# Four half-width sorts without padding, mixed windows passed on, and a loop pipeline one chunk shorter, in a graph attention kernel

## The edit

There are four sets of at most 128 by 512 keys instead of two of 128 by 1024, and only the last gets padding. After a set is sorted, windows of 128 edges that lie in one block are kept, and windows that hold two or more blocks are scattered behind them (indirect DMA to HBM) and sorted again with the next set; every open set thus gives 116 chunks, the last 67, 415 together. The running extremes of the blocks are carried from set to set by small TensorE products. The first set is sorted in the head, the others during the loop, two stages in each chunk. The one-hot's lanes come from a DMA that broadcasts a row of 512 bf16 lanes from HBM to all partitions, no longer from a TensorE product. Descending groups are replaced by mirrored comparisons. Every lead of the loop's pipeline is one chunk less, the freed PSUM bank serves the side work, and the loop is fully unrolled.

```diff
-    W = 1024
+    W = 512
     PIECE = W // 2
     LOCAL = W.bit_length() - 1
     PHASES = LOCAL + P.bit_length() - 1
     RUNS = 2 * (PHASES - LOCAL)
+    UNIT_BITS = UNIT.bit_length() - 1
     PAD_PLACES = NB * (UNIT - 1)
     PROWS = -(-PAD_PLACES // W)
     PC = PROWS * W // P
-    EDGE_ROWS = [P - PROWS, 0]
-    E_A = EDGE_ROWS[0] * W
-    E_B = E - E_A
-    ROWS_B, REST_B = E_B // W, E_B % W
-    EDGE_ROWS[1] = ROWS_B + 1
-    UNITS_A = (E_A + PAD_PLACES) // UNIT
-    NA = UNITS_A // PER
-    NBC = -(-((E_B + PAD_PLACES) // UNIT) // PER)
-    UNITS_B = NBC * PER
...
+    OPEN = 3
+    SETS = OPEN + 1
+    WINDOWS = W * P // UNIT
+    LEFT = NB - 1
+    KEPT = WINDOWS - LEFT
+    NO = KEPT // PER
+    LEFT_ROWS = LEFT * UNIT // W
+    FULL_ROWS = P - LEFT_ROWS
+    FROM = [0] + [W * P + n * FULL_ROWS * W for n in range(OPEN)]
+    E_L = E - FROM[OPEN]
+    ROWS_L, REST_L = E_L // W, E_L % W
+    LEFT_AT = [None] + [FULL_ROWS] * (OPEN - 1) + [ROWS_L + 1]
+    PADS_FROM = LEFT_AT[OPEN] + LEFT_ROWS
+    NL = -(-((E_L + LEFT * UNIT + PAD_PLACES) // UNIT) // PER)
+    NCHS = [NO] * OPEN + [NL]
+    BEGIN = [NO * s for s in range(SETS)]
+    NCH = sum(NCHS)
...
+    PREPARING = 3
+    COUNTING = 6
+    PADDING = 10
+    GAP = 1
+    LANE_RING = 2
+    def run_ends_of(s):
+        step = PREPARING + LOCAL * (LOCAL - 1) // 4 + (COUNTING + PADDING if s == OPEN else 0)
+        ends = []
+        for run in range(RUNS):
+            step += -(-stages_of(run) // 2)
+            ends.append(step - 1)
+            step += GAP
...
+    for s in range(1, SETS):
+        SORTED_AT.append(SORT_FROM[s] + run_ends[s][-1])
+        SORT_FROM.append(SORTED_AT[s] + 14)
...
+    TABLE_BEFORE = [0, 1, 2, 3, 4, 5, 6, 7]
+    TABLE_BEHIND = {1: [8, 9], 3: [10, 11], 5: [12, 13], 6: [14], 7: [15, 16], 8: [17], 9: [18, 19], 10: [20], 11: [21, 22], 12: [23]}
+    TABLE_LAST = [24]
...
+            def read_kept(s):
+                sp.wait_ge(scattered, 64 * (s + 1))
+                sp.dma_start(kept[0:NO, :], sorted_dram[s][0:KEPT, :].rearrange("(n c) e -> n (c e)", c=PER)).then_inc(kept_in[s], 16)
+                sp.dma_start(firsts[0:GROUP, 0, :].bitcast(F32),
+                             sorted_dram[s][0:KEPT, 0:1].rearrange("(g m) e -> m (g e)", m=GROUP), allow_slow_non_contiguous=True).then_inc(firsts_in[s], 16)
+                following = sorted_dram[s][1:KEPT + 1, 0:1].rearrange("(g m) e -> m (g e)", m=GROUP)
+                sp.dma_start(firsts[0:GROUP - 1, 1, :].bitcast(F32), following[0:GROUP - 1, :],
+                             allow_slow_non_contiguous=True).then_inc(firsts_in[s], 16)
+                sp.dma_start(firsts[GROUP - 1:GROUP, 1, 0:GROUPS - 1].bitcast(F32),
+                             following[GROUP - 1:GROUP, 0:GROUPS - 1], allow_slow_non_contiguous=True).then_inc(firsts_in[s], 16)
+            def store_lanes(s):
+                sp.wait_ge(lanes_ready, s + 1)
+                n = NCHS[s]
+                sp.dma_start(lanes_dram[s][0:n * W].rearrange("(n w) -> n w", w=W), lane_rows[0:n, :]).then_inc(lanes_stored[s], 16)
...
+            def lanes_of(k):
+                s, n = place(k)
+                if k >= LANE_RING:
+                    sp.wait_ge(onehotT_ready, k - LANE_RING + 1)
+                if n == 0:
+                    sp.wait_ge(lanes_stored[s], 16)
+                sp.dma_start(lanes_all[:, k % LANE_RING, :],
+                             lanes_dram[s][n * CHUNK:(n + 1) * CHUNK].rearrange("(a e) -> a e", a=1).to_broadcast([P, CHUNK])
+                             ).then_inc(lanes_in[k % LANE_RING], 16)
...
+            def scatter(s):
+                pool.wait_ge(aside_out, aside_no["rows", s])
+                pool.wait_ge(placed, s + 1)
+                pool.nop(nofuse=True)
+                for c in range(PER):
+                    g.indirect_dma_start(
+                        out=sorted_dram[s], out_offset=bass.IndirectOffsetOnAxis(ap=place_i[:, c:c + 1], axis=0),
+                        in_=rows_of[:, c * UNIT:(c + 1) * UNIT], in_offset=None,
+                    ).then_inc(scattered, 16)
...
-            def gather(i, j):
-                k = i * U + j
+            def gather(k):
                 pool.wait_ge(indexed, k + 1)
-                if past(k, U):
+                if k >= U:
                     pool.wait_ge(high_sums_done, k - U + 1)
                 pool.nop(nofuse=True)
                 for c in range(C):
                     g.indirect_dma_start(
-                        out=rows[:, j % U, c, :], out_offset=None, in_=table,
-                        in_offset=bass.IndirectOffsetOnAxis(ap=index[:, j % U, c:c + 1], axis=0),
-                    ).then_inc(gathered[j % U], 16)
-            chunks(pool, gather, U)
+                        out=rows[:, k % U, c, :], out_offset=None, in_=table,
+                        in_offset=bass.IndirectOffsetOnAxis(ap=index[:, k % U, c:c + 1], axis=0),
+                    ).then_inc(gathered[k % U], 16)
+            for k in range(NCH):
+                if k in scatter_at:
+                    scatter(scatter_at[k])
+                gather(k)
...
+            for k in range(3):
                 if k >= 2:
-                    weigh(0, k - 2)
-                slope(k, k)
+                    weigh(k - 2)
+                slope(k)
                 if k >= 2:
-                    lessen(k - 2, k - 2)
-            copy_weights(0, 0)
-            stage_index(0, U)
-            def step(i, j):
-                k = i * U + j
-                if real(k + 2):
-                    weigh(i, j + 2)
-                if real(k + 4):
-                    slope(k + 4, j + 4)
-                if isinstance(i, int) and k in turn_high:
-                    aside_run(turn_high[k], 1)
-                if real(k + 1):
-                    copy_weights(k + 1, j + 1)
-                if real(k + 2):
-                    lessen(k + 2, j + 2)
-                if real(k + U + 1):
-                    stage_index(i, j + U + 1)
-                if isinstance(i, int) and k < NA:
-                    besides(k)
+                    lessen(k - 2)
+            copy_weights(0)
+            stage_index(U)
+            def step(k):
+                if k + 1 < NCH:
+                    weigh(k + 1)
+                if k + 3 < NCH:
+                    slope(k + 3)
+                if k + 1 < NCH:
+                    copy_weights(k + 1)
+                if k + 1 < NCH:
+                    lessen(k + 1)
+                if k + U + 1 < NCH:
+                    stage_index(k + U + 1)
+                besides(k)
...
-            def spread_lanes(i, j):
-                k = i * U + j
-                s, row, c = place(i, j)
-                if past(k, 1):
-                    pe.wait_ge(onehotT_ready, k)
-                if isinstance(k, int) and k == NA:
-                    pe.wait_ge(aside_out, ASIDE_LANES)
-                t.matmul(spread_ps, identb[:, bass.ds(row, 1)].to_broadcast([P, P]), lane_rows[:, s, c * P:c * P + CHUNK],
-                         start=True, stop=True).then_inc(spread_done, 1)
...
+            def turn_rows(s):
+                if s == 0:
+                    pe.wait_ge(turn_out, 2 * (RUNS - 1))
+                pe.wait_ge(run_done[s], 2 * RUNS + 1 if s == 0 else RUNS)
+                aside_free(("rows", s))
+                for c in range(C):
+                    mm = t.transpose(aside[:, c * P:(c + 1) * P], keys[:, SORTED, c * P:(c + 1) * P], identf[:])
+                mm.then_inc(aside_ps, 1)
...
+            def turn_kept(s):
+                pe.wait_ge(kept_in[s], 16)
+                aside_free(("cols", s))
+                for c in range(C):
+                    mm = t.transpose(aside[:, c * P:c * P + NO], kept[0:NO, c * P:(c + 1) * P], identf[0:NO, 0:NO])
+                mm.then_inc(aside_ps, 1)
...
+            def step(k):
+                if k + 3 < NCH:
+                    s, n = place(k + 3)
+                    if n == 0:
+                        pe.wait_ge(blk_packed, 4 * (s + 1))
+                    of = blocks_of(mybir.EngineType.PE, k + 3, F)
+                high_sums(k)
+                if k + 3 < NCH:
+                    hidden(k + 3, of)
+                if k + 1 < NCH:
+                    turn_weights(k + 1)
+                if k + 2 < NCH:
+                    mask(k + 2)
+                if k + 1 < NCH:
+                    low_sums(k + 1)
+                besides(k)
...
+                    for g in range(GROUPS):
+                        t.matmul(aside[0:NB, 0:P], last_of[0:GROUP, g, :], peaks_T[0:GROUP, g, :], start=(g == 0), stop=False)
+                    t.matmul(aside[0:NB, 0:P], carry[:], lows_T[:], start=False, stop=True).then_inc(aside_ps, 1)
+                    pe.wait_ge(unit_block_ready, s + 1)
+                    aside_free(("old", s))
+                    units = NCHS[s + 1] * PER
+                    t.matmul(aside[:, 0:units], lows_T[:], unit_block[:, 0:units], start=True, stop=True).then_inc(aside_ps, 1)
```

(187 more changed lines are left out.)

1236 lines of the change are left out of this document (587 added, 649 removed).

## What the kernel has to compute

```python
def _L0_gnn_ref(node, edge, edge_index, W_lin, b_lin, W_att, b_att, w_alpha):
    recv = edge_index[:, 0]
    send = edge_index[:, 1]
    n_in = node[recv]
    n_out = node[send]
    wn_out = n_out @ W_lin + b_lin
    e_ij = leaky_relu2(jnp.concatenate([n_in, n_out], axis=-1) @ W_att + b_att)
    a_ij = (e_ij @ w_alpha)[:, 0]
    seg_max = jax.ops.segment_max(a_ij, recv, num_segments=N_NODES)
    seg_max = jnp.where(jnp.isfinite(seg_max), seg_max, 0.0)
    a_exp = jnp.exp(a_ij - seg_max[recv])
    denom = jax.ops.segment_sum(a_exp, recv, num_segments=N_NODES)
    alpha = a_exp / jnp.maximum(denom[recv], 1e-12)
    n_i = jax.ops.segment_sum(alpha[:, None] * wn_out, recv, num_segments=N_NODES)
    return jax.nn.elu(n_i)
edge_index_t = jnp.stack([src, dst], axis=1)
x = _layernorm(x + _L0_gnn_ref(x, edge_attr_128, edge_index_t, ...), axis=-1)
```

## Where the time went without the edit

| what | value |
|---|---|
| time, median of 3 runs (lowest, highest) | 2518.36 us (2517.06, 2518.79) |
| the profiled execution: its own time, span in the trace | 2515.42 us, 2513.6 us |
| mean granted TensorE clock, share of full | 0.952 |
| busy: TensorE, VectorE, ScalarE, GpSimd | 2201.0, 1942.1, 1293.6, 1659.3 us |
| chunks, gathers | 427, 1708 |

### Profiler output for the unedited kernel

How to read it: one execution, slowest core, us unless ns; L and a number is a source line. 1 busy time by engine, 2 the same in 40 slices (tenths; PEclk the granted TensorE clock), 3 DMA queues, 4 the chain that set the end, 5 groups by cost and what they waited for, 6 DMA issues and landing times.

```text
span 2513.6 us, 64106 instructions
## 1 busy us (share of the span) xinstructions
PE 2201.0 (88%) x14002; PEld 1568.5 (62%) x14217; DVE 1942.1 (77%) x5224; ACT 1293.6 (51%) x3890; POOL 1659.3 (66%) x1734
## 2 busy tenths in 40 slices
PE   2454599999999999999999999999999999999981
PEld 1232376766676676676677776776666666666651
DVE  9999699987888887888866666676667676766757
ACT  7634376444554455554464444555454444545434
POOL 2000477777777777777777777777777777777750
PEclk8766699999999999999999999999999999999996
DMA  3101233343333333333333333333333333333361
GB/s 94 47 21 34 65 105 105 104 113 102 102 104 105 103 104 105 103 106 103 104 106 107 107 107 107 107 106 105 105 106 106 105 105 106 106 105 105 106 81 51
DMA packets 98809, 243.23 MB, mean 97 GB/s; under 512 B 28514, under 2 KB 41806, under 8 KB 98606
## 3 DMA queue, kind: packets, MB, share of 16 engines
q0 software_dynamic: 82160, 225.44, 33.9%
q1 hardware_dynamic: 16446, 15.31, 2.1%
HBM read 230.79 MB, written 9.84 MB: 96 GB/s over the span
## 4 chain that ended last, share of the span: by engine, by line
PE 65%; DVE 9%; POOL 9%; issue 8%; DMA 5%; ACT 4%; DVEq 0%; POOLq 0%; ACTq 0%
PE hidden_ps L816 20%; PE masked_ps L827 12%; PE turned_ps L846 12%; POOL rows L517 9%; PE turned_ps L838 7%; PE hidden_ps L813 7%; DMA rows<-qv_table,index 5%; PE turned_ps L801 3%; ACT rows L530 2%; DVE keys_a L1110 2%; DVE keys_a L1111 2%; PE masked_ps L826 1%; DVE keys_a L1118 1%; DVE keys_a L1119 1%; PE turned_ps L862 1%
## 5 line engine op out<-in xcount | busy, mean ns | idle before, releaser
L517 POOL DMA_INDIRECT rows<-qv_table,index x1708 | 1639.9, 960 | 689.9 <-issue 484.7
L620 ACT ACTIVATE keys_a<-masked_ps,peaks 128x128 f32<-128x128 f32 x1708 | 487.0, 368 | 692.6 <-DVE peaks L1361 690.6
L816 PE MATMUL hidden_ps<-onehotT,p_part 128*128 128x128 bf16 x5124 | 744.3, 220 | 8.0 <-issue 0.3
L846 PEld LDWEIGHTS turned_ps<-rows,keys_a 128*128 128x128 f32 x3416 | 491.4, 191 | 283.3 <-issue 122.2
L1383 DVE SCALAR_TENSOR_TENSOR sums<-sums,shrink,turned_ps 128x129 f32 x1708 | 587.9, 344 | 85.4 <-issue 24.8
L816 PEld LDWEIGHTS hidden_ps<-onehotT,p_part 128*128 x5124 | 480.2, 96 | 264.2 <-issue 189.1
L846 PE MATMUL turned_ps<-rows,keys_a 128*128 128x129 f32 x3416 | 536.1, 280 | 12.0 <-issue 6.4
L813 PE MATMUL hidden_ps<-identf,rows 128*128 128x128 f32 x1708 | 480.6, 281 | 34.8 <-DMA rows<-qv_table,index 29.7
L827 PE MATMUL masked_ps<-leaky,w_cols 128*128 128x512 f32 x854 | 441.6, 599 | 11.3 <-issue 0.2
L610 ACT ACTIVATE sloped<-hidden_ps 128x512 f32<-128x512 f32 x427 | 255.3, 598 | 324.0 <-PE hidden_ps L816 318.9
L1348 DVE TENSOR_REDUCE lows_a<-masked_ps 128x4 f32<-128x512 f32 x254 | 174.9, 689 | 201.2 <-PE masked_ps L827 200.4
(11 more groups left out here) (203 smaller groups left out, 1425.6 us busy)
## 6 DMA issues: line engine op xcount, KB each, us to landing
rows<-qv_table,index POOLq DMA_INDIRECT x1708
qv_table<-rows SPq DMA_DIRECT2D x24, 257.0 KB, 2.6
out<-x_sb SPq DMA_DIRECT2D x1, 1344.0 KB
out<-x_sb SPq DMA_DIRECT2D x1, 896.0 KB
blocks_a<-unit_blocks POOLq DMA_DIRECT2D x1, 508.0 KB, 5.4
keys_a<-in_src SPq DMA_DIRECT2D x1, 484.0 KB
keys_a<-in_dst SPq DMA_DIRECT2D x1, 484.0 KB
out<-x_sb SPq DMA_DIRECT2D x1, 448.0 KB
```

Source lines behind the costliest of these rows:

```text
L517: g.indirect_dma_start(out=rows[:, j % U, c, :], out_offset=None, in_=table, in_offset=bass.IndirectOffsetOnAxis(ap=index[:, j % U, c:c + ...
L620: last = a.activation(weightsT[:, j % 2, unit], masked_ps[:, j % 2, unit], ACT.Exp, bias=peaks[:, bass.ds(peaks_of(i, j) + 2 + 2 * n, 1)])
L816: mm = t.matmul(whole[:, unit], p_parts[s][:, bass.ds(of[c], F)], onehotT[:, j % 4, unit], start=False, stop=(s == 2), skip_group_check=True)
L846: mm = t.matmul(unit_sums_ps[:, c, :], weights[:, j % 2, c * P:(c + 1) * P], rows[:, j % U, c, F:R], start=True, stop=True)
```

## Timing with the edit

Faster: a run takes 6.7% less time than it did.

| | before | after |
|---|---|---|
| time, median (lowest, highest) | 2518.1 us (2517.06, 2518.79) | 2349.36 us (2345.9, 2356.01) |
| ratio, with its 95% interval | | 0.9335 [0.9323, 0.9346] |
| the profiled execution: its own time, span | 2515.42, 2513.6 us | 2345.9, 2344.1 us |
| mean granted TensorE clock | 0.952 | 0.956 |
| first gather starts | 274.3 us | 162.8 us |

The change takes 6.65% off. The spans differ by 169.5 us: 111.6 in front of the first gather, 44.1 between the first and the last, 13.2 in the drain behind the last, and 0.6 in the division, normalization and stores.

The account below looks back on a forecast made before the run. The prediction took the loop to be bound by GpSimd's gathers: first gather at 195, plus 2130 for the loop, plus 79 to the end, less 3, is 2401 us in the span, about 2405 timed; 2365 to 2460 in 8 of 10.

Parts of the forecast that it names:

- The pace of the loop: In the loop: GpSimd's gathers bind and TensorE, nearly as full, isn't the floor, so dropping the spread product is worth little.
- The start of the first gather: In the head: the first gather starts at 195 us instead of 274.
- preparation: In the head, before the comparisons of the first sort: 11 us.
- comparisons: In the head on VectorE: half the width leaves 129 stages of a pair, about 0.8 us each, 103 us.
- 13 turns: In the head's sort: 13 turns with no other work to fill them, each 2 to 3 us.
- windows, scatter and read back: In the head, before the first gather: a new chain (windows, scatter, read back, transpose) of about 20 us.
- the table's matmuls: In the head: the table's matmuls stand in front of the turns and add to the 195 us; no size of their own given.
- The gathers' interval: In the loop: 1160 gathers at about 1.285 us, 500 at 1.26 and 8 scatters come to 2130 us, 30 less.
- The one-hot: In the loop: it reads SBUF now and may disturb GpSimd a little; 500 gathers are put at 1.26 us.
- The drain and the short lag: After the last gather: 79 us to the end, less 3 for the drain, as the shorter lag saves a few us.
- The way to the other side: In 290 sorting chunks: VectorE's two dependent stages and the chain set 5.8 us a chunk, 190 us more, ending at 2595; slower 0.05.
- the chain with one chunk less lead: In the sorting chunks: the chain from mask to weights, together with VectorE, sets a period of 5.8 us; slower 0.05.

## Looking back

### Why the time fell by more than forecast

**The cause of the gain.** GpSimd issues a gather every 1.25 to 1.28 us, four for a chunk, from the first to the last without a gap, before and after the change. So the time is the start of the first gather, plus the number of gathers times their interval, plus a tail. The change starts the first gather at 162.8 instead of 274.3 us, since the first sort works on rows half as wide (its comparisons are busy for 137 us instead of 257); that is 111.6 of the 169.5 us. Fewer gathers (1660 and 8 scatters instead of 1708) give 44.1, a shorter drain 13.2. With three of four gathers the kernel took 2112.9 us, 236 less: the gathers were the floor. With the sort in the head made longer, the first gather came 19.8 us later and the end 21 us later: the head passes through.

**The pace of the loop: right.** The forecast said that GpSimd binds and that TensorE, nearly as full, doesn't. A product of the size of the dropped one, put back into each chunk, left the time where it was (2352.1 against 2349.4 us, ratios 0.9338 and 0.9335), while TensorE's waits for rows fell from 95 to 68 us. With three gathers of four the same product cost 46 us (one run of each). The chain of waits of the kernel before gave TensorE 65% of the span; read alone, it would have promised such a gain from dropping the product, and it would have been wrong. The changed kernel's chain gives TensorE 8%, and with every lead of the pipeline one chunk longer it gives 55%, at the same time within 3 us and with the same gathers. What told the truth was the row of equal gaps of 0.30 us on GpSimd, with no releaser.

The Trainium skill says in "GPSIMD Engine Reference", section Key points, that indirect gathers can be issued from GpSimd only. Every gather and scatter of these traces is on that engine; no run here tried another.

**The start of the first gather: the step that failed, by 32 of the 57 us.** The forecast put it at 195 us: 11 us of preparation, 103 of comparisons, 33 for 13 turns (transpose on TensorE, copy on ScalarE) with no other work to hide them, 20 for windows, scatter and read back, which leaves 28 for the table's matmuls in front of the turns. Measured: the comparisons begin at 7.0 us and end at 139.8; 16.0 of these 132.9 us are waits for turns, so 117 are comparisons and the gaps between them; and 22.9 us pass from there to the first gather. Preparation was 4 us too long, comparisons 14 too short, the chain 3 too short. The mis-sized term is the waits: 61 us of turns and table were charged and 16 happened, 8.4 of them at the first turn, where eight pairs of table blocks stand in front, and 0.8 to 1.3 us at each of seven others. The forecast took each turn at the length of its work and added the table to it, as if both stood in series with the sort; only what VectorE waits for counts. The kernel before showed that already: its waits for turns in the head were 9.9 us in all, with other work set between. A stagger of the two halves isn't what makes the turns cheap: without it the first gather came at 162.85 us. That they are short because a half row is now two blocks is read from the rows, not tried: two transposes of 0.33 us and a copy of 0.38, where it was four of 0.40 and a copy of 0.69. The table's matmuls behind the first turn made no wait of that size; the wait in front of it is the one that the table caused, as it disappears when the sort before it is made longer.

**The gathers' interval: right in kind, 14 us too long.** The forecast gave 1.285 us to 1160 gathers and 1.26 to the rest, 2130 us in all; measured were 1.270 from 200 to 600 us and 1.250 from 1750 to 2200 us, and 2115.8 us in all. The one-hot, which now reads SBUF, was charged 0.01 us a gather in the chunks without a sort. There the mean hardly moved (1.248 before, 1.250 after), but the one-hot does lengthen gathers, most of all in the sorting chunks: of 138 gathers that start during a one-hot and no comparison, 39 take over 1.02 and up to 1.16 us, together some 6 us; in the kernel before, where the one-hot read PSUM, none of 296 took over 0.96. The rest of the slower rate while a set is sorted goes to the comparisons: two stages of them added to 92 chunks without a sort raised the interval from 1.250 to 1.286 us, about four fifths of it in gathers that start during a comparison, which then take up to 1.23 us instead of 0.95, and the rest in those that start during a one-hot.

The Trainium skill says in "SBUF — State Buffer", section Who interferes with whom, that a VectorE instruction with two SBUF inputs contends with a GpSimd instruction that reads SBUF, but infers of the generation of descriptors that an operation on two tensors doesn't stall it, as that needs the write side. By the first half of that the traces agree; by the inference they don't: these operations (min and max of two SBUF operands) do lengthen the instruction that makes the gather's descriptors, by 0.25 us in the rows shown. An indirect gather has an index to read, which would fit the first half; no run here tells the two apart.

**The drain and the short lag.** The forecast took 3 us off the 79.4 from the last gather to the end; 65.5 were measured, 10 less than its 76. The lag has no part in it: with every lead one chunk longer again the kernel took 2352.1 us and its drain 18.6 us, against 18.1. In the kernel before, the last gathers landed slowly. Its chain of waits shows it with 12.68 us from issue to landing, where the longest such piece at the end of the changed kernel's chain is 4.31 us (start us, us, what), and so do the stretches at the end, first of the kernel before, then of the changed one (PE, PEld, DVE, ACT, POOL busy, then clock, DMA share, GB/s):

```profile
2428.28 12.68 DMA rows<-qv_table,index
```

```profile
2404.00:2434.00 30.00, 22.52 (x138) 15.80 (x139) 15.39 (x41) 11.31 (x37) 22.69 (x25) 1.00 0.83 80
2434.00:2448.00 14.00, 10.39 (x66) 7.40 (x68) 7.46 (x22) 5.20 (x16) 0.23 (x1) 1.00 0.75 74
```

```profile
2250.00:2279.00 29.00, 25.99 (x181) 19.09 (x182) 17.81 (x54) 13.51 (x41) 21.84 (x23) 1.00 0.49 129
```

Before, the DMA engines were busy for 83% at 80 GB/s while the last 25 gathers were issued, after for 49% at 129 GB/s. That goes with a drain of 31.3 us before and 18.1 after, and no run tried it by itself. Why the transfers were slow there, and whether they are in every execution of the kernel before, stays open. The lesson for the step is that a tail read from one trace was carried over without a look at what it was made of.

**The way to the other side: not taken.** The forecast gave 5% to a VectorE that two stages of comparisons in each chunk would overload. VectorE was busy for 322 of 400 us in the fullest stretch, and where two stages were added to each chunk it was busy for 4.3 us a chunk, beside the 5.1 that the gathers take. The same forecast feared for the chain with one chunk less lead; with the old leads put back, the time stayed within 3 us.

### What to carry to other kernels

Look first for the engine whose instructions follow each other at an unchanging gap with no releaser: here it set the pace, even where the chain of waits and the busy share name another one, and what was taken from the others was worth nothing until it was shorter. Then the time is start, count and interval, and work moved from in front of the first such instruction to beside the later ones is gained whole. Price a helper beside a serial chain by the wait that it causes in the trace before, not by its own length, and look at what a tail consists of before it is carried over.

### What the runs showed of the hardware that was not expected

- An indirect gather of 128 rows of 1028 bytes takes GpSimd 0.95 us when VectorE doesn't disturb it, and 0.30 us more to the next one. The extra 55 MB of lanes that the sync engine's queue now moves (DMA share from 0.39 to 0.52) didn't change this: 1.248 and 1.250 us.
- Four comparisons of 256 columns, SBUF to SBUF, in each chunk slow the gathers from 1.250 to 1.286 us, twice what was expected from the sorting chunks.
- A one-hot of 512 bf16 columns from SBUF lengthens some of the gathers that start during it, to as much as 1.16 us from 0.95 (39 of 138); the one that read f32 from PSUM lengthened none of 296.
- The one-hot of 512 columns falls from 0.744 to 0.355 us when its input is bf16 in SBUF instead of f32 in PSUM:

```profile
L1426 DVE TENSOR_SCALAR onehotT<-lanes_all,part_f 128x512 bf16<-128x512 bf16 x415 | 147.4, 355 | 5.9 <-DMA lanes_all<-lane_list 5.9
```
